# Gate biases folded into the input weights, and the attention tail's scaling moved to ScalarE, in a metaformer layer on eight cores

## The chip, the cores and the metric

The kernel runs on all 8 cores of one Trainium2 chip, one image of the batch on each core; the cores do not exchange data. The metric is the device time of the slowest core in microseconds (us). Engines are named as the profile names them: PE (TensorE; PEld is its weight load), DVE (VectorE), ACT (ScalarE), POOL (GpSimd), SP (SyncE, which issues most DMAs).

## The reference

For each image of 64x64 positions (4096 tokens) with C = 256 channels:

```
n = layernorm(x)
q, k, v = relu(n Wq + bq), relu(n Wk + bk), relu(n Wv + bv)      # 32 columns each
x = x + relu(softmax(q k^T) v Wo + bo)
xi, xf, xg, xo = layernorm(x) U_* + b_*                          # 256 columns each
for t in 0..4095:                                                # a recurrence over the tokens
    i, o = sigmoid(xi + h V_i), sigmoid(xo + h V_o);  g = tanh(xg + h V_c)
    c = h*c + i*g;   h = o*tanh(c)
out = x + h at every t
```

The forget gate f is computed by the reference and not used. Both layer norms have no weights, so a normalised token has a mean of zero over its 256 channels.

## The kernel before

**Tiling.** The 4096 tokens stand as 32 tiles ("units" u) of 128. The attention of a unit goes over the 4096 keys in 8 chunks of 512, and each chunk is a "slot" (u, c). The order on every engine is written out by hand: each engine runs its own `slot(u, c)` in order, and two tables (`WHEN` for the tile pipeline, `STEP` for the recurrence) say in which slot of a unit each small step stands. Instructions of different engines meet only at semaphores, and within an engine's queue everything waits behind the instruction ahead.

**Attention.** In a slot PE makes 4 score products (L1124), one product for a later tile's row maximum ("peak", L1111, read by DVE's `chunk_max` L546, two banks in turn), and two times 4 products that mix the values (L1135, L1143). ACT takes the exponential of a chunk (`probs`, L928), POOL makes the low half of it (`probs_lo`, L376), and PE mixes a chunk two slots after its score. The scores alternate between two banks, so score c+1 waits for the exponential of chunk c-1.

**Tail of a tile.** One bank, `misc`, is shared in turn by small steps of a tile: the transposed mix (L1150), the output projection `project_out` (L1158, 257 columns: the softmax's sum and 256 channels), the turned maxima `turn_max` (L1117), the turned normalised tokens `turn_tokens` (L1164). `misc_free` makes each wait until the one before it has been read. After `project_out`, DVE takes the reciprocal of the sum (`rsum`, L631), scales and clips 256 columns in the bank (L633) and adds them to the token (`x_all`, L637); the last of these hands the bank back. Then DVE makes the token's statistics, POOL its inverse root and shift (L361, L365, L369), ACT the normalised token `l_n` (L941) and its high half `l_hi` (L945), DVE the low half `l_lo` (L648).

**Recurrence.** The sequence is cut into 64 segments that run side by side, each of 48 warm-up steps and 64 steps (112 in all, a column per segment); a flag checks at the end that they agree. Steps 0 to 57 run inside the attention loop from unit 3 on, two to a unit (slots 2 and 6 hold the products with the state, L1199); steps 58 to 111 run after it (L1192 for the inputs of two steps at once, L1253, L1270 and L1292 for the state). Three gates of 256 make six areas of 128 outputs. In half precision with a high and a low part, an area's input takes 2x3 products (`U_hi` with `l_hi` and `l_lo`, `U_lo` with `l_hi`), and one more with `ones2` and `bias_parts` that adds the bias: 7 an area (`PRODUCTS`), 42 a step, dealt over three slots by `GATE_INPUTS` (L1216). A step of the recurrence then goes PE products, ACT tanh of the gates (L958), DVE `i_g`, `two_c`, ACT tanh of the cell (L977), DVE `h_hi`, PE again.

**Setup.** Units 0 to 2 have no recurrence yet; there DVE scales and splits the weights of the recurrence and the biases (L464 to L506), with ACT's `high_V` and `high_U` (L892, L893, L899, L900). Before the loop stands a front part over 8 groups of tiles that makes keys, queries, values and the first tile's maxima; its last step on DVE is `maximum(0)`, after which PE turns the maxima and the loop begins.

## Time and profile before

| what | us |
|---|---|
| median of 3 runs | 597.01 (593.53 to 649.33) |
| the profiled execution | 595.53 |
| its span, slowest core (core 5) | 593.6 |
| spans of the 8 cores | 589.8 to 593.6 |
| PE, DVE, ACT, POOL busy | 521.8 (88%), 485.7 (82%), 345.2 (58%), 333.8 (56%) |
| attention loop without recurrence (units 0 to 2) | about 72 to 110 |
| attention loop with recurrence (units 3 to 31) | about 110 to 451 |
| recurrence alone | about 451 to 586 |

The span is the profiled execution from the first to the last instruction. In a timeline a row is a start, a length, engine, line, operation and tiles; "[0.58 <-DVE x_all L637]" is idle time before it and what ended it. A matmul's length includes its way through the array (0.19 us for one of 64 columns), while the next one starts 0.03 us later, so the cost of a matmul on a busy PE is read from the starts. Buffer numbers are left out of names (`ones2` reads `ones`, bank7 reads `bank`).

### The profile page before, as it was taken

How to read it: one execution, taken by the hardware profiler on the slowest of the kernel's cores; microseconds unless marked ns; L12 is line 12 of the kernel's file. 1: busy time of each engine (PE TensorE's matmuls, PEld its weight loads, DVE VectorE, ACT ScalarE, POOL GpSimd, SP SyncE). 2: the span in 40 equal slices, each digit the busy share in tenths (PEclk: the TensorE clock that was granted, in tenths of full speed). 3: DMA queues.
4: the chain of work that ended last, by engine and by line, in shares of the span. 5: the costliest groups of instructions: out<-in, count | busy, mean ns of one | idle time of the engine just before them, and what ended most of it. 6: DMA issues, size and time to landing. Idle time of an engine off the chain costs nothing.

```text
span 593.6 us, 27703 instructions; the slowest of 8 cores (589.8 to 593.6 us)
## 1 busy us (share of the span) xinstructions
PE 521.8 (88%) x11543; PEld 459.1 (77%) x11543; DVE 485.7 (82%) x1834; ACT 345.2 (58%) x879; POOL 333.8 (56%) x404
## 2 busy tenths in 40 slices
PE   0498667889999999999999999999998999999993
PEld 0365345778888888888888888888887999999993
DVE  1887598888888888888888888899876788888885
ACT  0589456656666666666666666666664344444442
POOL 7255456977877887787778778877883000000000
PEclk9999877999999999999999999999999999999997
DMA  6920000000000000000000000000000121111111
GB/s 120 223 74 2 2 1 1 2 4 4 2 4 3 3 4 3 3 3 4 4 4 2 4 4 2 4 4 2 4 4 3 41 56 33 33 30 30 31 30 29
DMA packets 12817, 12.15 MB, mean 20 GB/s; under 512 B 2705, under 2 KB 12690, under 8 KB 12690
## 3 DMA queue, kind: packets, MB, share of 16 engines
q1 hardware_dynamic: 12258, 10.33, 7.7%
q8 instruction: 93, 1.52, 1.0%
q14 instruction: 34, 0.28, 0.2%
q10 hardware_dynamic: 432, 0.02, 0.0%
HBM read 6.15 MB, written 4.19 MB: 17 GB/s over the span
## 4 chain that ended last, share of the span: by engine, by line
PE 61%; DVE 25%; ACT 4%; issue 4%; POOL 1%; DVEq 0%; POOLq 0%; ACTq 0%
DVE chunk_max L546 12%; PE bank L1199 10%; PE bank L1192 10%; PE bank L1124 7%; PE bank L1111 7%; PE bank L1216 6%; PE bank L1270 6%; PE bank L1135 3%; PE bank L1292 3%; DVE bank L633 2%; PE bank L1143 2%; PE bank L1054 2%; DVE x_all L637 2%; PE bank L1117 2%; PE bank L1164 1%
## 5 line engine op out<-in xcount | busy, mean ns | idle before, releaser
L376 POOL TENSOR_TENSOR probs_lo<-probs 128x512 f16<-128x512 f32 x256 | 259.9, 1041 | 75.9 <-ACT probs L928 75.8
L546 DVE TENSOR_REDUCE chunk_max<-bank 128x1 f32<-128x512 f32 x256 | 175.6, 688 | 34.1 <-PE bank L1111 33.9
L928 ACT ACTIVATE probs<-bank 128x512 f32<-128x512 f32 x256 | 148.5, 594 | 24.6 <-PE bank L1124 23.5
L1111 PE MATMUL bank<-keys,queries 128*128 128x512 f16 x256 | 100.3, 393 | 4.7 <-POOL queries L325 3.1
L1124 PE MATMUL bank<-queries,keys 128*128 128x128 f16 x1024 | 100.8, 222 | 1.4 <-ACT queries L922 1.4
L1216 PE MATMUL bank<-l_hi,U_lo 128*128 128x64 f16 x696 | 84.3, 193 | 0.0
L1216 PE MATMUL bank<-l_hi,U_hi 128*128 128x64 f16 x696 | 84.2, 193 | 0.0
L1216 PE MATMUL bank<-l_lo,U_hi 128*128 128x64 f16 x696 | 84.2, 193 | 0.0
L1216 PEld LDWEIGHTS bank<-l_hi,U_hi 128*128 128x128 f16 x696 | 64.4, 98 | 19.9
L1135 PE MATMUL bank<-vals,probs 128*128 128x66 f16 x1024 | 75.2, 196 | 1.5 <-ACT mix_q L932 1.5
L1124 PEld LDWEIGHTS bank<-queries,keys 128*128 128x128 f16 x1024 | 64.6, 99 | 3.5 <-ACT queries L922 2.2
L1216 PE MATMUL bank<-ones,bias_parts 128*128 128x64 f16 x348 | 67.2, 193 | 0.0
L1143 PE MATMUL bank<-vals,probs_lo 128*128 128x33 f16 x1024 | 65.2, 178 | 0.0
L1216 PEld LDWEIGHTS bank<-l_hi,U_lo 128*128 128x128 f16 x696 | 64.5, 98 | 0.0
L1216 PEld LDWEIGHTS bank<-l_lo,U_hi 128*128 128x128 f16 x696 | 64.5, 98 | 0.0
L1192 PE MATMUL bank<-l_hi,U_lo 128*128 128x128 f16 x324 | 63.9, 219 | 0.0
L1192 PE MATMUL bank<-l_lo,U_hi 128*128 128x128 f16 x324 | 62.6, 219 | 0.0
L1192 PE MATMUL bank<-l_hi,U_hi 128*128 128x128 f16 x324 | 62.6, 219 | 0.0
L1135 PEld LDWEIGHTS bank<-vals,probs 128*128 128x128 bf16 x1024 | 53.5, 100 | 5.5 <-ACT mix_q L932 2.0
L963 ACT ACTIVATE t_all<-bank 128x128 f32<-128x128 f32 x100 | 22.4, 277 | 57.9 <-PE bank L1270 57.9
L1199 PEld LDWEIGHTS bank<-h_hi,V_lo 128*128 128x128 f16 x696 | 43.7, 98 | 6.9 <-DVE h_hi L731 6.9
L1199 PE MATMUL bank<-h_hi,V_lo 128*128 128x64 f16 x696 | 48.6, 193 | 0.4 <-DVE h_hi L731 0.4
(216 smaller groups left out, 1554.8 us busy)
## 6 DMA issues: line engine op xcount, KB each, us to landing
x_all<-in_x_dram SPq DMA_DIRECT2D x16, 256.0 KB, 9.3
out_dram<-y_out SPq DMA_DIRECT2D x64, 64.0 KB, 2.1
V_raw<-in_L_ffn_V_i_dram SPq DMA_DIRECT2D x1, 256.0 KB, 8.6
U_raw<-in_L_ffn_U_i_dram SPq DMA_DIRECT2D x1, 256.0 KB, 8.0
V_raw<-in_L_ffn_V_c_dram SPq DMA_DIRECT2D x1, 256.0 KB, 7.4
U_raw<-in_L_ffn_U_c_dram SPq DMA_DIRECT2D x1, 256.0 KB, 7.3
V_raw<-in_L_ffn_V_o_dram SPq DMA_DIRECT2D x1, 256.0 KB, 6.5
U_raw<-in_L_ffn_U_o_dram SPq DMA_DIRECT2D x1, 256.0 KB, 6.4
```

Of the source, the lines that this page charges most:

```text
L376: pool.tensor_tensor(probs_lo[:, k % PARTS, :], probs[:, k % FULL, :], probs_top[:, k % FULL, :], ALU.subtract).then_inc(low_done, 1)
L546: V.tensor_reduce(chunk_max[:, c:c + 1], peak_bank(u, c)[:, :], AX.X, ALU.max).then_inc(peak_read, 1)
L928: A.activation(probs[:, k % FULL, :], score_ps[k % 2][:, :], ACT.Exp, bias=LN_SHIFT, scale=score_scale).then_inc(exp_done, 1)
L963: A.activation(t_ig[:, :].rearrange("p (g k b) -> p g k b", g=2, k=KC)[:, :, k, :], z.rearrange("p (g b) -> p g b", g=2), ACT.Tanh, scale= ...
L1111: E.matmul(peak_bank(u, c)[:, :], queries[:, u * P:(u + 1) * P], keys[:, c * CH:(c + 1) * CH], start=True, stop=True).then_inc(peak_scored, 1)
L1124: last = E.matmul(score_ps[c % 2][:, j * P:(j + 1) * P], keys[:, c * CH + j * P:c * CH + (j + 1) * P], queries[:, u * P:(u + 1) * P], star ...
L1135: E.matmul(mix_ps[:, 0:2 * VW], probs_top[:, k % FULL, part], vals[:, t, :], start=t == 0, stop=False, skip_group_check=True)
L1143: last = E.matmul(mix_ps[:, 0:VW], probs_lo[:, k % PARTS, part], vals[:, t, 0:VW], start=False, stop=t == TILES - 1, skip_group_check=True)
L1192: E.matmul(area, a, b, start=k in (0, IG) or halved and k == PRODUCTS, stop=False, skip_group_check=True)
L1199: return E.matmul(z_step[n % 2][:, j * SEGS:(j + 1) * SEGS], w[:, c, j * P:(j + 1) * P], h[:, c, :], start=False, stop=False, skip_group_c ...
L1216: E.matmul(z_step[n % 2][:, j * SEGS:(j + 1) * SEGS], a, b, start=k == 0, stop=False, skip_group_check=True)
L1270: return E.matmul(half_area(m, j)[:, n % PER, :], w[:, c, j * P:(j + 1) * P], h[:, c, :], start=False, stop=False, skip_group_check=True)
```

## The change

Two things are changed.

1. **Tail of a tile.** DVE still takes the reciprocal (`row_sums`, slot 4). ACT now scales and clips the 256 columns out of the bank into an SBUF tile `attn` (`attended_scaled`, slot 5, ahead of that slot's exponential), and the bank is free after that instead of after DVE's addition. DVE adds `attn` to the token as before.
2. **Biases.** The product with `ones2` is gone: 6 products an area, 36 a step. The tokens' halves now hold the token plus 1 (`TOKEN_SHIFT`), and the input weights are made to have a zero mean over the channels with bias/256 added to each: since the normalised token sums to zero, the product is the same plus the bias. PE computes minus the means of `U_raw` (`input_means`, fp32, before the last peaks of the front part), DVE adds them and scales the biases (`centre_inputs`, just ahead of `maximum(0)`), and DVE scales the weights and adds the biases (`scaled_U`, three times in the setup) where ACT did it. The setup of `bias_parts` and `ones2` is gone.

```diff
-    WHEN = {... 'project': 4, 'attended': 4, ...}
+    WHEN = {... 'project': 4, 'row_sums': 4, 'attended': 5, ...}
-    GATE_INPUTS = ((-1, 0, 14), (0, 14, 28), (1, 28, 42))
+    GATE_INPUTS = ((-1, 0, 12), (0, 12, 24), (1, 24, 36))
...
+            def centre_inputs():
+                dve.wait_ge(means_ready, 1)
+                first_two = U_raw[:, :, 0:2, :].rearrange("p k g n -> p k (g n)")
+                V.tensor_tensor(first_two, z_step[0][:, :].unsqueeze(1).broadcast_to((P, KC, 2 * C)), first_two, ALU.add)
+                V.tensor_tensor(U_raw[:, :, 2, :], z_step[1][:, 0:C].unsqueeze(1).broadcast_to((P, KC, C)), U_raw[:, :, 2, :], ALU.add)
+                for g, half in enumerate(halves):
+                    last = V.tensor_scalar(bias_raw[:, g, :], bias_raw[:, g, :], half * Z / C / TOKEN_SHIFT, None, ALU.mult)
+                link(last)
...
-            def scale_bias():
-                dve.wait_ge(ident_ready, 5)
-                V.tensor_scalar(ones2[:, :], ones2[:, :], ones_by[:, :], None, ALU.mult)
-                for g, half in enumerate(halves):
-                    last = V.tensor_scalar(bias_raw[:, g, :], bias_raw[:, g, :], b_by[0:HALF, :], half, ALU.mult, ALU.mult)
-                link(last)
-            def split_bias():
-                bias = bias_raw[:, :, :].rearrange("p g n -> p (g n)")
-                low = slice(HALF // 2, HALF)
-                link(V.tensor_copy(bias_parts[0:HALF, :], bias))
-                V.tensor_tensor(bias_parts[low, :], bias[low, :], bias_parts[low, :], ALU.subtract)
+            def scaled_U(g):
+                dve.wait_ge(low_parts_done, g + 2)
+                bias = bias_raw[:, g, :].unsqueeze(1).broadcast_to((P, KC, C))
+                V.scalar_tensor_tensor(scaled_part(3 + g), U_raw[:, :, g, :], U_by[:, g:g + 1], bias, ALU.mult, ALU.add).then_inc(U_scaled, 1)
...
+                if t == 9:
+                    centre_inputs()
...
-            def attended_scaled(a):
+            def row_sums(a):
                 dve.wait_ge(projected, a + 1)
-                V.reciprocal(rsum[:, :], misc[:, 0:1]).then_inc(tail_chain, 1)
-                dve.wait_ge(tail_chain, 2 * a + 1)
-                V.tensor_scalar(misc[:, 1:C + 1], misc[:, 1:C + 1], rsum[:, :], 0.0, ALU.mult, ALU.max).then_inc(tail_chain, 1)
+                V.reciprocal(rsum[:, :], misc[:, 0:1]).then_inc(rsum_ready, 1)
             def attended_added(a):
-                dve.wait_ge(tail_chain, 2 * a + 2)
-                V.tensor_tensor(x_all[:, a, :], misc[:, 1:C + 1], x_all[:, a, :], ALU.add).then_inc(t_ready, 1)
+                dve.wait_ge(attended, a + 1)
+                V.tensor_tensor(x_all[:, a, :], attn[:, :], x_all[:, a, :], ALU.add).then_inc(t_ready, 1)
...
             def high_U(g):
...
-                A.activation(U_hi[:, :, g * C:(g + 1) * C], U_raw[:, :, g, :], ACT.Copy, scale=U_by[:, g:g + 1])
-                A.activation(scaled_part(3 + g), U_raw[:, :, g, :], ACT.Copy, scale=U_by[:, g:g + 1]).then_inc(U_high, 1)
+                act.wait_ge(U_scaled, g + 1)
+                A.activation(U_hi[:, :, g * C:(g + 1) * C], scaled_part(3 + g), ACT.Copy).then_inc(U_high, 1)
...
+            def attended_scaled(a):
+                act.wait_ge(rsum_ready, a + 1)
+                wait(act, t_ready, a)
+                A.activation(attn[:, :], misc[:, 1:C + 1], ACT.Relu, scale=rsum[:, :]).then_inc(attended, 1)
...
                 for a in token_at("copy_turned", u, c):
                     copy_turned(a)
+                for a in token_at("attended", u, c):
+                    attended_scaled(a)
                 exp_full(u, c)
...
             def project_out(a):
                 pe.wait_ge(mix_ready, a + 1)
-                misc_free(t_ready, a + 1)
+                misc_free(attended, a + 1)
...
-            PRODUCTS = 1 + 3 * KC
+            PRODUCTS = 3 * KC
...
-                    if n == 0:
-                        a, b = bias_parts[:, w], ones2[:, :]
-                    else:
-                        c, part = divmod(n - 1, 3)
+                    c, part = divmod(n, 3)
...
+            def input_means():
+                pe.wait_ge(l_loaded, 16 * 9)
+                pe.wait_ge(ident_ready, 4)
+                for gates, area in ((slice(0, 2), z_step[0][:, 0:2 * C]), (slice(2, 3), z_step[1][:, 0:C])):
+                    for c in range(KC):
+                        last = E.matmul(area, mean_of[:, :], U_raw[:, c, gates, :].rearrange("p g n -> p (g n)"),
+                                        start=c == 0, stop=c == KC - 1)
+                last.then_inc(means_ready, 1)
```

Where the steps stand on the engines, before and after (the lines of the changed kernel have other numbers). First ACT in slots 4 to 7 of a unit in the middle of the loop, before:

```order
L936 ACTIVATE mix_t<-bank 66x128
L928 ACTIVATE probs<-bank 128x512 x2
L977 ACTIVATE bank<-two_c 128x128
L928 ACTIVATE probs<-bank 128x512
L922 ACTIVATE queries<-bank 32x128
L928 ACTIVATE probs<-bank 128x512
L958 ACTIVATE t_all<-bank 128x384
```

and in the changed kernel:

```order
L923 ACTIVATE mix_t<-bank 66x128
L915 ACTIVATE probs<-bank 128x512
L928 ACTIVATE attn<-bank,rsum 128x256
L915 ACTIVATE probs<-bank 128x512
L969 ACTIVATE bank<-two_c 128x128
L915 ACTIVATE probs<-bank 128x512
L909 ACTIVATE queries<-bank 32x128
L915 ACTIVATE probs<-bank 128x512
```

The new step stands between the exponentials of chunks 4 and 5: chunk 5, the cell's tanh and chunks 6 and 7 are now behind it. Next DVE in the same slots, before:

```order
L546 TENSOR_REDUCE chunk_max<-bank 128x1
L662 TENSOR_TENSOR two_c<-bank,hc 128x128
L631 RECIPROCAL rsum<-bank 128x1
L633 TENSOR_SCALAR bank<-bank,rsum 128x256
L546 TENSOR_REDUCE chunk_max<-bank 128x1
L637 TENSOR_TENSOR x_all<-bank,x_all 128x256
L731 SCALAR_TENSOR_TENSOR h_hi<-t_all,bank 128x128
```

and in the changed kernel:

```order
L539 TENSOR_REDUCE chunk_max<-bank 128x1
L651 TENSOR_TENSOR two_c<-bank,hc 128x128
L622 RECIPROCAL rsum<-bank 128x1
L539 TENSOR_REDUCE chunk_max<-bank 128x1
L626 TENSOR_TENSOR x_all<-attn,x_all 128x256
L720 SCALAR_TENSOR_TENSOR h_hi<-t_all,bank 128x128
```

One instruction is gone, the rest stand as they stood. Last, DVE at the end of the front part, in the changed kernel (before, rows 2 to 4 were not there):

```order
L539 TENSOR_REDUCE chunk_max<-bank 128x1 x2
L466 TENSOR_TENSOR U_raw<-bank,U_raw 128x2x512
L467 TENSOR_TENSOR U_raw<-bank,U_raw 128x2x256
L469 TENSOR_SCALAR bias_raw<-bias_raw 128x256 x3
L543 TENSOR_REDUCE neg_max<-chunk_max 128x1
L547 TENSOR_SCALAR max_cols<-neg_max 128x1
```

The five new instructions stand between the last peak of the front part and the maximum that the loop's first turn waits for.

## Rows read from the trace of the kernel before

**Rows 1.** Timeline of PE in one unit (start, length, engine, line, operation, idle before).

```profile
300.09 0.19 PE L1216 MATMUL bank<-ones,bias_parts 128*128 128x64 f16 x1
...
300.50 0.29 PE L1135 MATMUL bank<-vals,probs 128*128 128x66 f16 x4
...
302.31 0.20 PE L1199 MATMUL bank<-h_hi,V_lo 128*128 128x64 f16 x1
...
304.07 0.38 PE L1111 MATMUL bank<-keys,queries 128*128 128x512 f16 x1
...
305.48 0.62 PE L1158 MATMUL bank<-Wo_x,mix_t 66*128 66x257 f32 x2
...
307.55 0.25 PE L1143 MATMUL bank<-vals,probs_lo 128*128 128x33 f16 x4
308.38 0.30 PE L1117 MATMUL bank<-ident,max_cols 128*128 128x128 f32 x1 [0.58 <-DVE x_all L637]
...
308.96 0.19 PE L1199 MATMUL bank<-h_hi,V_lo 128*128 128x64 f16 x1
...
320.04 0.30 PE L1117 MATMUL bank<-ident,max_cols 128*128 128x128 f32 x1 [0.58 <-DVE x_all L637]
```

**Rows 2.** Groups by line: count, busy us, mean ns, idle before.

```profile
L1216 PE MATMUL bank<-ones,bias_parts 128*128 128x64 f16 x348 | 67.2, 193 | 0.0
...
L633 DVE TENSOR_SCALAR bank<-bank,rsum 128x256 f32<-128x256 f32 x32 | 15.8, 493 | 1.1
...
L941 ACT ACTIVATE l_n<-x_all,l_shift,l_rstd 128x256 f32<-128x256 f32 x32 | 19.0, 595 | 2.8 <-POOL l_shift L369 2.8
...
L945 ACT ACTIVATE l_hi<-bank 128x256 f16<-128x256 f32 x32 | 12.3, 385 | 18.7 <-PE bank L1164 18.7
```

**Rows 3.** Timeline of DVE in the same unit.

```profile
301.37 0.69 DVE L546 TENSOR_REDUCE chunk_max<-bank 128x1 f32<-128x512 f32 x1 [0.19 <-PE bank L1111]
301.98 0.28 DVE L731 SCALAR_TENSOR_TENSOR h_hi<-t_all,bank 128x128 f16<-128x128 f32 x1
...
306.61 0.16 DVE L631 RECIPROCAL rsum<-bank 128x1 f32<-128x1 f32 x1
...
308.15 0.28 DVE L731 SCALAR_TENSOR_TENSOR h_hi<-t_all,bank 128x128 f16<-128x128 f32 x1
```

**Rows 4.** Timeline of ACT in unit 30 and the start of unit 31.

```profile
433.48 1.07 ACT L928 ACTIVATE probs<-bank 128x512 f32<-128x512 f32 x2
...
439.57 0.60 ACT L941 ACTIVATE l_n<-x_all,l_shift,l_rstd 128x256 f32<-128x256 f32 x1 [0.31 <-POOL l_shift L369]
440.08 0.26 ACT L977 ACTIVATE bank<-two_c 128x128 f32<-128x128 f32 x1
```

**Rows 5.** Timeline of POOL over the same time.

```profile
434.14 4.04 POOL L376 TENSOR_TENSOR probs_lo<-probs 128x512 f16<-128x512 f32 x4 [1.46 <-ACT probs L928]
...
439.27 0.26 POOL L369 TENSOR_SCALAR l_shift<-l_mv,l_rstd 128x1 f32<-128x1 f32 x1
```

**Rows 6.** Timeline of DVE in the setup of units 0 and 1.

```profile
91.65 1.66 DVE L489 TENSOR_SCALAR bias_raw<-bias_raw,b_by 64x256 f32<-64x256 f32 x3
...
95.72 0.95 DVE L496 TENSOR_TENSOR bias_parts<-bias_raw,bias_parts 32x768 f16<-32x768 f32 x1
```

**Rows 7.** Timeline of PE: the front part's last peak, the end of unit 1.

```profile
69.88 0.58 PE L1111 MATMUL bank<-keys,queries 128*128 128x512 f16 x1 [3.08 <-POOL queries L325]
...
99.86 0.45 PE L1117 MATMUL bank<-ident,max_cols 128*128 128x128 f32 x1 [2.44 <-DVE x_all L637]
```

**Rows 8.** Chain of waits in the recurrence alone (start, length, what).

```profile
521.04 0.70 PE bank L1270 x24
...
525.85 0.70 PE bank L1270 x24
```

**Rows 9.** Timeline of PE: the last two steps of the recurrence.

```profile
580.95 0.19 PE L1270 MATMUL bank<-h_hi,V_lo 128*128 128x64 f16 x1
...
583.25 0.20 PE L1270 MATMUL bank<-h_hi,V_lo 128*128 128x64 f16 x1 [0.82 <-DVE h_hi L696]
```

More of the change, by code:

```diff
@@ L58, in metaformer_layer @@
     HIGH_V_AT, HIGH_U_AT = ((0, 1), (0, 4), (0, 6)), ((1, 1), (1, 2), (1, 3))
+    TOKEN_SHIFT = 1.0
     LEAD = 4
-    WHEN = {'copy_mix': 2, 'turn_mix': 3, 'copy_turned': 4, 'project': 4, 'attended': 4, 'stats': 6, 'roots': 7, 'norm': 9, 'turn_tokens': 10, 'high': 11, 'low': 10, 'turn_max': 6, 'row': 6, 'added': 5, 'root': 7, 'shifted': 7}
+    WHEN = {'copy_mix': 2, 'turn_mix': 3, 'copy_turned': 4, 'project': 4, 'row_sums': 4, 'attended': 5, 'stats': 6, 'roots': 7, 'norm': 9, 'turn_tokens': 10, 'high': 11, 'low': 10, 'turn_max': 6, 'row': 6, 'added': 5, 'root': 7, 'shifted': 7}
     STEP = {'state': 2, 'gates': 3, 'cell': 3, 'tanh': 5, 'hidden': 5, 'cell_sum': 4, 'hidden_lo': 5, 'state_lo': 2, 'state_o': 2}
-    GATE_INPUTS = ((-1, 0, 14), (0, 14, 28), (1, 28, 42))
+    GATE_INPUTS = ((-1, 0, 12), (0, 12, 24), (1, 24, 36))
     x_halves = x.rearrange("b h w c -> (b h w) c").rearrange("(g t j) c -> j g t c", j=PER, t=TILES)
@@ L104, in metaformer_layer @@
         bn_seen = sb("bn_seen", [P, 1])
-        peaks, l_peaks = sb("peaks", [P, 6]), sb("l_peaks", [P, 4])
+        peaks, l_peaks = sb("peaks", [P, 6]), sb("l_peaks", [P, 3])
         top_col, top_row = sb("top_col", [6, 1]), sb("top_row", [6, P])
@@ L110, in metaformer_layer @@
             sb("W_by", [P, 1]), sb("W_back", [P, 1]), sb("qkv_by", [P, 3]), sb("proj_by", [P, 3]), sb("score_by", [P, 1]))
-        span, inv_r, r_pow = sb("span", [P, 2]), sb("inv_r", [P, 2]), sb("r_pow", [P, 2])
+        span, inv_r = sb("span", [P, 1]), sb("inv_r", [P, 1])
         U_by = sb("U_by", [P, 3])
-        b_by, var_by, ones_by = (sb(name, [P, 1]) for name in ("b_by", "var_by", "ones_by"))
+        var_by = sb("var_by", [P, 1])
         x_all = sb("x_all", [P, TILES, C])
@@ L133, in metaformer_layer @@
         rsum = sb("rsum", [P, 1])
+        attn = sb("attn", [P, C])
         l_n = sb("l_n", [P, C])
@@ L332, in _ @@
             pool.memset(max_cols[:, :], 0.0)
-            pool.memset(ones2[:, :], 0.0).then_inc(ident_ready, 1)
+            pool.memset(mean_of[:, :], -1.0 / C).then_inc(ident_ready, 1)
             pool.wait_ge(ident_ready, 4)
-            for r in range(0, HALF, HALF // 2):
-                pool.memset(ones2[r:r + 1, :], 1.0)
-            pool.memset(bias_parts[HALF:P, :], 0.0).then_inc(ident_ready, 1)
-            pool.wait_ge(ident_ready, 5)
             pool.memset(queries[QK:P, :], 0.0)
@@ L528, in recurrence_setup @@
                     low_V(1)
+                    scaled_U(0)
                 if (u, c) == (0, 7):
                     low_V(2)
+                    scaled_U(1)
                 if (u, c) == (1, 1):
-                    scale_bias()
                     low_U(0)
-                if (u, c) == (1, 3):
-                    split_bias()
+                    scaled_U(2)
+                if (u, c) == (1, 4):
+                    low_U(1)
                 if (u, c) == (1, 6):
-                    low_U(1)
+                    low_U(2)
                 if (u, c) == (1, 7):
                     first_state()
-                if (u, c) == (2, 1):
-                    low_U(2)
             def read_peak(u, c):
@@ L647, in token_low @@
                 dve.wait_ge(l_hi_done, a + 1)
-                V.tensor_tensor(l_lo[:, :, a * P:(a + 1) * P], misc[:, 0:C].rearrange("p (k n) -> p k n", k=KC),
-                                l_hi[:, :, a * P:(a + 1) * P], ALU.subtract).then_inc(l_lo_done, 1)
+                V.scalar_tensor_tensor(l_lo[:, :, a * P:(a + 1) * P], misc[:, 0:C].rearrange("p (k n) -> p k n", k=KC), TOKEN_SHIFT,
+                                       l_hi[:, :, a * P:(a + 1) * P], ALU.add, ALU.subtract).then_inc(l_lo_done, 1)
             def input_gate(sig, n, kept=False):
@@ L769, in slot @@
                     cell_sum(first, n, True)
-                for a in token_at("attended", u, c):
-                    attended_scaled(a)
+                for a in token_at("row_sums", u, c):
+                    row_sums(a)
                 for a in token_at("added", u, c):
@@ L945, in token_high @@
                 A.activation(l_hi[:, :, a * P:(a + 1) * P], misc[:, 0:C].rearrange("p (k n) -> p k n", k=KC),
-                             ACT.Copy).then_inc(l_hi_done, 1)
+                             ACT.Identity, bias=TOKEN_SHIFT).then_inc(l_hi_done, 1)
             def gates(sig, n, m):
@@ L1023, in _ @@
                     cell_tanh(first, n)
+                if n == KEPT:
+                    attended_scaled(TILES - 1)
                 if n == KEPT + 1:
```

58 lines of the change are left out of this document (22 added, 36 removed).

## Prediction, before the result was known

> **What bounds the kernel now.** I read the busy shares by stage first, then one unit of the loop on every engine. The kernel is three stretches: up to about 110 us a front part and setup, then the attention loop with the recurrence, then the recurrence alone.
>
> In the loop the pattern repeats exactly: PE's turn of the maxima stands at 308.38 and again at 320.04 [rows 1], so a unit takes 11.66 us, and there are 28 such periods between the turn of unit 2 and that of unit 30. PE is the bound with one hole: it waits 0.58 us at the turn for DVE's addition `x_all`, which hands the shared bank back [rows 1]. By the starts it is more: the four small products before it begin at 307.55 [rows 1] and take about 0.1 together, so without the wait the turn would stand at 307.65, 0.73 us earlier. The rest of the unit PE runs back to back. DVE trails PE: its maximum of a peak waits for PE (0.19 us at 301.37 [rows 3]), and PE's state products in slot 2 start at 302.31 [rows 1], right after DVE's `h_hi` of 301.98 with 0.28 us [rows 3]. So that place has no slack at all, and the one at the turn hides whatever would be late behind it.
>
> In the recurrence alone two steps take 525.85 - 521.04 = 4.81 us [rows 8], 2.405 a step, PE without a gap. The dependent chain of one step, from its first state product round to the next, is seen bare in the last steps, where no inputs fill PE: 583.25 - 580.95 = 2.30 us, with 0.82 us idle before the second [rows 9]. PE is ahead of that chain by 0.1 us a step only.
>
> **What goes and what comes, part by part.**
>
> *Bias products.* The 14 input products of a slot start at 300.09 and the next work at 300.50 [rows 1]: 0.41 / 14 = 0.029 us each. In the loop 348 go [rows 2], 12 a unit, 0.35 us a unit. Alone, PE's unit would shrink from 11.66 - 0.73 = 10.93 to 10.58 us. Afterwards 27 pairs of steps lose 6 each, 162 of twice the columns, so 0.058 each, 0.35 us for two steps.
>
> *The bank handed back by ScalarE.* A new ACT instruction of 128x256 with one scale per partition. The trace has none; the row from the same bank without it takes 385 ns, one from SBUF with two per-partition operands 595 ns [rows 2]. I take the middle, 0.49 us, with both as ends, since it has one such operand of the two. DVE's 493 ns [rows 2] go. ACT is busy 58%, so throughput is no question; its queue is. The rule that speaks against the move: the Trainium skill, page "ScalarE: Activation LUTs", section "Rules for kernel authors", gives relu and mul to VectorE and budgets about 0.3 us plus 0.83 ns an element for an ACTIVATE. That would be an estimate of 0.51 us here against my 0.49; the loop below would be 0.02 us longer by it.
>
> *What is late next.* First, at the turn: the state products at 308.96 [rows 1] need `h_hi` of 308.15 [rows 3], and by slot 2 (301.98 to 302.31) PE follows its start by 0.33 us, so they could start at 308.48: of the 0.73 us only 0.48 can be had there unless DVE gets earlier. Second, and longer, a new loop through the new step. It goes: PE's peak product of slot 3 at 304.07 [rows 1], DVE's `rsum` at 306.61 [rows 3], 2.54 us. From there 0.16 for the reciprocal and 0.04 for the hand-over (POOL's shift ends at 439.53 and ACT starts at 439.57 [rows 4, 5]), then 0.40 until ACT takes the next (0.49 less the 0.09 by which neighbours overlap; two of 0.6 take 1.07 [rows 4]): the exponential of chunk 5 starts 0.60 after `rsum`. It stood right behind chunk 4 before; now it waits for the reciprocal. POOL's `probs_lo` starts 0.66 after the exponential (433.48 to 434.14 [rows 4, 5]). From POOL's first of four to the shift is 439.27 - 434.14 = 5.13 us [rows 5]; chunk 5 is the second, so less 1.01: 4.12. Shift to ACT's `l_n` 0.30, to the tanh 0.51 (439.57, 440.08 [rows 4]), to `h_hi` 0.29 (the tanh's 0.26 and a hand-over), to PE's state products of slot 2 0.33. From these to the peak of slot 3 is 304.07 - 302.31 = 1.76 us [rows 1], with no bias product in it. The sum: 2.54 + 0.60 + 0.66 + 4.12 + 0.30 + 0.51 + 0.29 + 0.33 + 1.76 = 11.11 us. This is longer than PE's own 10.58 and than what DVE's path through both `h_hi` gives (about 10.95, my estimate: 10.58, plus 0.73 - 0.48 = 0.25 at the turn, plus 0.12 at slot 2, where the two products that slot 1 loses only make PE wait). So a unit takes 11.1 us: 0.55 saved, times 28 = **-15.4 us**. The ends 385 and 595 ns move the loop by -0.10 and +0.10, that is by 2.9 us in all.
>
> *Last two units.* Units 30 and 31 have no further peaks to read and already run on POOL's side of that loop: ACT waits 0.31 us for the shift [rows 4]. There the exponential behind the new step costs what PE saves and up to 0.5 us more each: **+1.0 us**.
>
> *Front and setup.* PE's means are 1536 fp32 columns; 257 take at most 0.62 us [rows 1], so at most 3.7, about 2.7 by the start of the next instruction; PE stands idle 3.08 us before its last peak [rows 7], which hides them or all but 0.6. DVE's centring is in front of everything: two additions of 1024 and 512 elements at 0.69 us for 512 [rows 3], nearly 2, and three scalings, 1.66 for three like them [rows 6]: +3.5. Gone from DVE in units 0 and 1: 1.66 and 0.95 [rows 6], two more passes over 768 columns at about 0.9 each, and half a dozen small ones like 0.16 [rows 3]: -5.3. New there: three `scaled_U` of 512 elements, +1.9. Sum 0. At the turns of units 1 and 2 PE waits for `x_all`, 2.44 us in unit 1 [rows 7]; that wait shrinks by about 0.75 each (chunk maximum and addition no longer ahead, the exponential of chunk 5 instead). Together **-1.5 us**, give or take 2. The bias rows now go to 128 partitions instead of 64, long before they are read: nothing.
>
> *Recurrence alone.* PE's 4.81 for two steps would be 4.46, but the chain allows no less than 2 x 2.30 = 4.60: 0.21 saved for two steps, 4.1 us over the 39 steps of this kind. The nine steps before them also turn one output tile each, so PE stands farther from the chain and two steps save 0.34: 1.5. Together **-5.6 us** of the 9.4 that the products cost. DVE's row sum and addition of the last tile merely change engine: nothing.
>
> Sum: -15.4 + 1.0 - 1.5 - 5.6 = -21.5. Against the profiled execution's 595.53 us that is **574 us**. The median of the runs shown, 597.01, stands 0.25% above that execution, which changes no verdict.
>
> **The rivals.**
>
> *A. All of it comes through.* If the exponential of chunk 5 were not late (POOL catching up) and DVE's path gave way, PE would be the bound: 0.35 + 0.73 = 1.08 a unit, 30 us, and up to 9.4 us afterwards: 595.5 - 30 - 1.5 - 9.4 = 555. For it: PE is the busiest engine. Against it: slot 2's products already start right behind `h_hi`. A half-way case, where only the POOL side of the loop is shorter than I add up, gives DVE's 10.95: 28 x 0.71 = 20, or 569.5, and lies in my forecast. Chance of less than 564: 0.10.
>
> *B. The wait only moves, and nothing is gained in the loop.* ACT's in-order queue is the mechanism: if the scale and clip holds it 1.0 us instead of 0.49, or the reciprocal comes 0.5 us later, the new loop is again 11.66. Then 595.5 - 1.5 - 5.6 + 1 = 589. For it: the loop as added up is only 0.55 us below the old period. Against it: no row of ACT with 256 columns is above 0.6 us. The rule of the Trainium skill quoted above ("ScalarE: Activation LUTs", "Rules for kernel authors") speaks for this one: it would have the step stay on VectorE. Chance of 582 to 600: 0.12.
>
> *C. Slower.* The same place, further on: score 7 on PE waits for the exponential of chunk 5, as do the tanh and exponentials behind it. If the row sum reached ACT, or ACT finished, 1.2 us later than I have it, a unit would take 12.3 us and the whole 595.5 + 0.65 x 28 - 6 = 607.6 us. It decides from a period of 12.3 on. Nothing on DVE ahead of `rsum` gets longer, so I give it 0.04.
>
> *D. It does not do what it says.* The order shows the products gone and the bank's release moved, so only the final check of the segments could: if the shifted tokens made it fail, the whole recurrence would run again one segment after the other, many times 600 us. 0.01, inside "slower".
>
> **How the numbers follow.** The forecast (units of 10.95 to 11.25 us) has 0.73, own range 566 to 580: its lower end is DVE's period with a better front, its upper end the 595 ns end, a front that costs 2 and a period of 11.25. A has 0.10, B 0.12, C and D 0.05. The range that leaves 2 in 10 out goes from 563 to 584. A verdict needs 2%, about what a measurement of this kernel tells from no change; below 585.1 is faster: forecast, A and the lower part of B, 0.87. The rest of B is "same", 0.08, and C with D slower, 0.05.
>
> **What would show it.** In the changed profile: the turn of the maxima without a wait for `x_all`, and periods between turns near 11.1 us; ACT idle before `attn` until `rsum`; the exponential of chunk 5 about 0.6 us after `rsum`; POOL contiguous from there to the shift; PE's remaining idle at the state products, ended by `h_hi`; after the loop 4.60 us for two steps, with PE idle and ended by `h_hi`; five DVE instructions of about 3.5 us ahead of the first maximum. Periods of 10.6 us would make A right and my loop wrong; periods of 11.6 with PE waiting at score 7 would make B right.

## The result, and where the time went

The changed kernel takes 585.54 us (median of 4 runs, 585.32 to 586.05), the kernel before in the same job 595.61 us (median of 4, 593.53 to 649.33). The run of 649.33 us was in a slower state of the chip and is left out of the ratio, which is 0.9843, with a 95% interval of 0.9817 to 0.9868: 1.6% faster, where 3.6% was forecast, and above the range of 563 to 584. By the bound of 2% it counts as no change.

The page of the changed kernel, span and busy shares (slowest core: 7):

```profile
span 583.7 us, 26720 instructions; the slowest of 8 cores (579.0 to 583.7 us)
...
PE 518.9 (89%) x11041; PEld 441.7 (76%) x11041; DVE 476.4 (82%) x1798; ACT 346.9 (59%) x908; POOL 338.7 (58%) x401
```

PE has only 2.9 us less to do by this list, though 510 products went (348 in the loop, 162 after it) and the means brought 8: a matmul's row counts its way through the array, which overlaps its neighbours. So the stages are compared by PE's turns of the maxima, on the slowest core of each kernel (core 5 before, core 7 after):

| stretch | before | after | difference | predicted |
|---|---|---|---|---|
| start to DVE's last `keys` of the front part | 66.85 | 66.27 | -0.6 | 0 |
| from there to the first turn of maxima | 5.04 | 7.16 | +2.1 | +3.5 |
| to the turn from which the loop was counted (110.30; now 109.70) | 38.41 | 36.27 | -2.1 | -4.9 |
| 28 periods of the loop | 325.43 | 316.19 | -9.2 | -15.4 |
| last turn to the end of the span | 157.87 | 157.81 | -0.1 | -4.6 |
| sum | 593.6 | 583.7 | -9.9 | -21.4 |

The first line is no effect of the change. It differs by up to 5 us between the cores of one execution (62.3 to 66.9 before, 61.0 to 66.3 after), and which core is slowest follows from it; the second line is the same within 0.12 us on all eight cores of each kernel. The middle lines of other cores agree: the median of the third goes from 38.9 to 36.6, and the fourth is 325.4 to 325.6 on every core before and 316.1 to 316.4 after.

**The loop.** PE, timeline of one unit, the answer to [rows 1]:

```profile
301.38 0.31 PE L1113 MATMUL bank<-ident,max_cols 128*128 128x128 f32 x1
...
307.48 0.20 PE L1192 MATMUL bank<-h_hi,V_lo 128*128 128x64 f16 x1 [0.27 <-DVE h_hi L720]
...
309.25 0.38 PE L1107 MATMUL bank<-keys,queries 128*128 128x512 f16 x1
...
312.65 0.31 PE L1113 MATMUL bank<-ident,max_cols 128*128 128x128 f32 x1
```

The turn waits for nothing now; the period is 312.65 - 301.38 = 11.27 us. What PE still waits for is `h_hi`, as the forecast had it. The other engines over the chain that was added up, from POOL's chunk 5 in one unit to POOL's chunk 5 in the next (compare [rows 3 to 5]):

```profile
301.61 0.41 DVE L626 TENSOR_TENSOR x_all<-attn,x_all 128x256 f32<-128x256 f32 x1
301.74 3.18 POOL L373 TENSOR_TENSOR probs_lo<-probs 128x512 f16<-128x512 f32 x3 [1.01 <-ACT probs L915]
...
304.81 0.29 DVE L645 SCALAR_TENSOR_TENSOR bank<-t_all 128x128 f32<-128x128 f32 x1
304.90 0.40 POOL L358 TENSOR_SCALAR l_rstd<-l_mv,eps,var_by 128x1 f32<-128x1 f32 x1
...
306.05 0.26 POOL L366 TENSOR_SCALAR l_shift<-l_mv,l_rstd 128x1 f32<-128x1 f32 x1
...
306.34 0.60 ACT L933 ACTIVATE l_n<-x_all,l_shift,l_rstd 128x256 f32<-128x256 f32 x1 [0.74 <-POOL l_shift L366]
306.85 0.26 ACT L969 ACTIVATE bank<-two_c 128x128 f32<-128x128 f32 x1
...
307.14 0.29 DVE L720 SCALAR_TENSOR_TENSOR h_hi<-t_all,bank 128x128 f16<-128x128 f32 x1 [0.21 <-ACT bank L969]
...
311.78 0.16 DVE L622 RECIPROCAL rsum<-bank 128x1 f32<-128x1 f32 x1
311.98 0.47 ACT L928 ACTIVATE attn<-bank,rsum 128x256 f32<-128x256 f32 x1 [1.09 <-DVE rsum L622]
312.35 0.59 ACT L915 ACTIVATE probs<-bank 128x512 f32<-128x512 f32 x1
...
313.01 1.18 POOL L373 TENSOR_TENSOR probs_lo<-probs 128x512 f16<-128x512 f32 x1 [1.01 <-ACT probs L915]
```

Every hand-over of the forecast's loop is there, each waiting for the one named. Measured in the forecast's order: peak to `rsum` 311.78 - 309.25 = 2.53 (2.54), `rsum` to exponential 0.57 (0.60), to POOL 0.66 (0.66), POOL's chunk 5 to the shift 306.05 - 301.74 = 4.31 (**4.12**), 0.29 (0.30), 0.51 (0.51), 0.29 (0.29), 0.34 (0.33), 309.25 - 307.48 = 1.77 (1.76). The sum is 11.27, the period. Only POOL's term is off: its three operations take 3.18 instead of 3.03, and `l_rstd` 0.40 instead of 0.34 (it now stands beside DVE's `i_g`, L645, whose inputs both lie in SBUF).

**The recurrence alone.** The chain of waits, two steps, the answer to [rows 8]:

```profile
505.27 0.95 PE bank L1185 x17
506.22 0.83 PE bank L1260 x24
507.05 0.35 PE bank L1282 x12
507.40 1.21 PE bank L1185 x19
508.61 0.82 PE bank L1260 x24
...
510.04 0.95 PE bank L1185 x17
```

510.04 - 505.27 = 4.77 us for two steps, where it was 4.81 and 4.60 was forecast. The input products of two steps are 17 + 19 instead of 20 + 22, but what they left is taken up by the state products (L1260 x24), 0.83 us instead of 0.70: they now start before all their operands are there, and PE waits a little inside the group.

### The profile page after: what moved, and what is told of

It reads as the page before. It is cut to its first block, busy times and chain, and to the rows that moved or that the text cites. A ratio compares the mean times of both kernels' runs of the same rounds, so it can differ in the third digit from the quotient of the medians.

```text
span 583.7 us, 26720 instructions; the slowest of 8 cores (579.0 to 583.7 us)
## 1 busy us (share of the span) xinstructions
PE 518.9 (89%) x11041; PEld 441.7 (76%) x11041; DVE 476.4 (82%) x1798; ACT 346.9 (59%) x908; POOL 338.7 (58%) x401
## 4 chain that ended last, share of the span: by engine, by line
PE 72%; DVE 10%; ACT 7%; issue 5%; POOL 4%; DMA 2%; ACTq 1%; DVEq 0%; POOLq 0%
PE bank L1192 11%; PE bank L1206 9%; PE bank L1185 9%; PE bank L1120 8%; PE bank L1107 7%; PE bank L1260 7%; PE bank L1131 5%; PE bank L1139 3%; PE bank L1282 3%; POOL probs_lo L373 2%; DVE chunk_max L539 2%; PE bank L1050 2%; PE bank L1154 2%; DMA bqk_raw<-in_L_conv_bk_dram 2%; ACT g_n L893 2%
## 5 line engine op out<-in xcount | busy, mean ns | idle before, releaser
L373 POOL TENSOR_TENSOR probs_lo<-probs 128x512 f16<-128x512 f32 x256 | 264.2, 1057 | 63.2 <-ACT probs L915 62.8
L915 ACT ACTIVATE probs<-bank 128x512 f32<-128x512 f32 x256 | 151.0, 592 | 19.1 <-PE bank L1120 18.1
L1206 PE MATMUL bank<-l_hi,U_lo 128*128 128x64 f16 x696 | 79.2, 193 | 0.0
L1206 PE MATMUL bank<-l_lo,U_hi 128*128 128x64 f16 x696 | 79.2, 193 | 0.0
L1206 PE MATMUL bank<-l_hi,U_hi 128*128 128x64 f16 x696 | 79.2, 193 | 0.0
L1120 PEld LDWEIGHTS bank<-queries,keys 128*128 128x128 f16 x1024 | 61.1, 98 | 9.2 <-ACT probs L915 6.4
L1185 PE MATMUL bank<-l_hi,U_hi 128*128 128x128 f16 x324 | 58.4, 220 | 0.0
L1185 PE MATMUL bank<-l_hi,U_lo 128*128 128x128 f16 x324 | 58.1, 219 | 0.0
L1185 PE MATMUL bank<-l_lo,U_hi 128*128 128x128 f16 x324 | 58.1, 219 | 0.0
L1192 PE MATMUL bank<-h_hi,V_hi 128*128 128x64 f16 x696 | 48.4, 193 | 0.0
```

Source lines behind the costliest of these rows:

```text
L373: pool.tensor_tensor(probs_lo[:, k % PARTS, :], probs[:, k % FULL, :], probs_top[:, k % FULL, :], ALU.subtract).then_inc(low_done, 1)
L915: A.activation(probs[:, k % FULL, :], score_ps[k % 2][:, :], ACT.Exp, bias=LN_SHIFT, scale=score_scale).then_inc(exp_done, 1)
L1120: last = E.matmul(score_ps[c % 2][:, j * P:(j + 1) * P], keys[:, c * CH + j * P:c * CH + (j + 1) * P], queries[:, u * P:(u + 1) * P], star ...
L1185: E.matmul(area, a, b, start=k in (0, IG) or halved and k == PRODUCTS, stop=False, skip_group_check=True)
L1192: return E.matmul(z_step[n % 2][:, j * SEGS:(j + 1) * SEGS], w[:, c, j * P:(j + 1) * P], h[:, c, :], start=False, stop=False, skip_group_c ...
L1206: E.matmul(z_step[n % 2][:, j * SEGS:(j + 1) * SEGS], a, b, start=k == 0, stop=False, skip_group_check=True)
```

## The experiments

Eight kernels ran, in two jobs of four; the kernel before took 593.75 us (median of 13) in the first and 594.77 (median of 7) in the second. The theory to be tested: in the loop the forecast chain holds and POOL's operations are stretched by DVE's addition, whose two inputs now both lie in SBUF; in the recurrence the bare chain was read too short.

### e1: only the biases folded

Changed kernel, with the tail of the tile on DVE as before:

```diff
+                dve.wait_ge(rsum_ready, a + 1)
+                V.tensor_scalar(misc[:, 1:C + 1], misc[:, 1:C + 1], rsum[:, :], 0.0, ALU.mult, ALU.max).then_inc(attended, 1)
...
-                V.tensor_tensor(x_all[:, a, :], attn[:, :], x_all[:, a, :], ALU.add).then_inc(t_ready, 1)
+                V.tensor_tensor(x_all[:, a, :], misc[:, 1:C + 1], x_all[:, a, :], ALU.add).then_inc(t_ready, 1)
...
-                for a in token_at("attended", u, c):
-                    attended_scaled(a)
                 exp_full(u, c)
...
-                misc_free(attended, a + 1)
+                misc_free(t_ready, a + 1)
```

> The changed kernel with the tail of a tile as it was before: DVE scales and clips in the bank and hands it back after its addition; only the biases are folded. Loop theory (a unit lasts as long as the longest chain of dependent work that comes back to itself, and PE's own work is not it): with the bank released by the addition that chain is peak of slot 3, DVE up to the addition 4.31 us, from the turn of the maxima to the state products of slot 2 5.59 - 0.12 (the bias products of slots 7 and 0; those of slot 1 only make PE wait for h_hi), and 1.76 back: 11.54 us a unit instead of 11.66, so 3.4 us in the loop, 0.6 in the front, about 1.4 afterwards: near 590 us. Rival (PE is the bound, every product counts): 0.35 us a unit and 4 to 9 us afterwards, 578 to 583 us.

Measured: 591.42 us, ratio 0.9956 (0.9939 to 0.9973), period 11.53 us. So of the 0.39 us that a period lost in the change, 0.13 comes from the products, as the loop's theory has it, and the rival's 578 to 583 us falls. DVE's addition reads the bank here, and POOL's three operations beside it take 3.04 us:

```profile
304.91 3.04 POOL L373 TENSOR_TENSOR probs_lo<-probs 128x512 f16<-128x512 f32 x3 [1.28 <-ACT probs L917]
...
306.93 0.41 DVE L628 TENSOR_TENSOR x_all<-bank,x_all 128x256 f32<-128x256 f32 x1
```

### e2: only the tail moved to ScalarE

The kernel before, its bias products kept, with the new tail (`row_sums`, `attended_scaled`, `attended_added` as in the change).

> The kernel before with the tail of the changed one: ACT scales and clips into SBUF ahead of the exponential of chunk 5 and hands the bank back; all bias products stay. Loop theory: the chain through rsum, the new step, the exponential of chunk 5, POOL, the token's shift, l_n, tanh, h_hi has no bias product in it, so units last 11.27 us as in the changed kernel, and the time is the changed kernel's within 1.5 us: 584 to 587 us; the recurrence alone keeps 2.405 us a step. Rival (both parts add up, each with its share): about 590 us, units of 11.4 to 11.5 us.

Measured: 586.92 us, ratio 0.9879 (0.9848 to 0.991), period 11.39 to 11.40 us. The period misses the theory's 11.27 by 0.12 and is about the rival's 11.4 to 11.5: the two parts' gains, 0.13 (e1) and 0.27, do add up to the change's 0.39. The rival's mechanism does not follow from that. In this trace each term of the loop is that of the changed kernel within 0.01 us, but for POOL's from chunk 5 to the shift, 4.42 instead of 4.31, and no bias product stands in the loop. The time lies within 584 to 587, which says little, since e2 also lacks the work of the centring. Addition and POOL's group start together, and the group takes 3.29:

```profile
301.50 0.42 DVE L632 TENSOR_TENSOR x_all<-attn,x_all 128x256 f32<-128x256 f32 x1
301.51 3.29 POOL L377 TENSOR_TENSOR probs_lo<-probs 128x512 f16<-128x512 f32 x3 [0.96 <-PE bank L1148]
```

This part alone takes 1.2% off, most of what the whole change does.

### e3: the exponential ahead of the scale and clip

```diff
+                exp_full(u, c)
                 for a in token_at("attended", u, c):
                     attended_scaled(a)
-                exp_full(u, c)
```

> The changed kernel with two ACT steps exchanged in slot 5 of a unit: the exponential of chunk 5 first, then scale and clip. The exponential no longer waits for the row sum; the new step starts when it did, since it waits for the row sum anyway. Loop theory: the chain through POOL is broken, what is left is DVE's path through h_hi in slots 6 and 2, 10.95 to 11.05 us a unit: about 578 us. Rival (something else, such as POOL's own rate or PE, sets 11.27): no change, 585.5 us.

Measured: **573.44 us**, ratio 0.9653 (0.9616 to 0.9691), period 10.97 us. By the ratios that is 1.9% below the changed kernel, for the order of two ScalarE instructions: the exponential of chunk 5 no longer waits for the reciprocal, POOL gets it earlier, and the forecast's long loop is cut at its second hand-over. What is left is 10.97, near the 10.95 that the forecast estimated for the path through DVE. The trace points there too: `h_hi` stands 0.70 us behind the tanh instead of 0.29, right behind a reduction on DVE. No run shows that this path alone sets the 10.97. The kernel came out below the 578 expected. Of the 12.1 us between the two profiled spans (583.7 and 571.6) 9.6 lie in the 28 periods, 0.9 in setup and end, and 1.5 in inputs that arrived earlier, which is chance. The addition also ends as POOL's group starts, which stays at 2.04 for two:

```profile
304.83 0.41 DVE L626 TENSOR_TENSOR x_all<-attn,x_all 128x256 f32<-128x256 f32 x1
...
305.17 2.04 POOL L373 TENSOR_TENSOR probs_lo<-probs 128x512 f16<-128x512 f32 x2 [0.22 <-ACT probs L915]
```

This version beats both kernels and is the one to use.

### e4: in e3, the addition behind the hidden state

```diff
-                for a in token_at("added", u, c):
-                    attended_added(a)
                 for n in step_at("hidden", u, c):
                     kept_hidden(n)
                 for n in step_at("hidden_lo", u, c):
                     kept_low(n)
+                for a in token_at("added", u, c):
+                    attended_added(a)
```

> As the run before, and in slot 5 DVE adds the attention to the token after the recurrence's hidden state instead of ahead of it, so that h_hi starts 0.33 us earlier. Loop theory: the stall at the state products of slot 6 goes, about 0.12 us at slot 2 stays, 10.7 us a unit: about 570 us. Rival (the token's statistics, now later, hold POOL and with it l_n): 11.0 us or more, no faster than the run before.

Measured: 575.37 us, ratio 0.9682 (0.9651 to 0.9713), period 10.99 us. The theory's 10.7 is missed, the rival was right. From tanh to `h_hi` it is 0.29 us instead of 0.70, but the statistics come late, POOL waits for them, and its shift stands 0.43 us farther behind its chunk 5 than in e3. The addition now begins inside POOL's first operation and takes 0.73 us, and POOL's second is longer too:

```profile
307.12 0.73 DVE L626 TENSOR_TENSOR x_all<-attn,x_all 128x256 f32<-128x256 f32 x1
```

```profile
306.54 2.22 POOL L373 TENSOR_TENSOR probs_lo<-probs 128x512 f16<-128x512 f32 x2 [0.22 <-ACT probs L915]
309.17 0.34 POOL L358 TENSOR_SCALAR l_rstd<-l_mv,eps,var_by 128x1 f32<-128x1 f32 x1 [0.42 <-DVE l_mv L633]
```

### e5: in the changed kernel, the addition ahead of POOL's chunk 5

```diff
+                for a in token_at("added", u, c):
+                    attended_added(a)
                 for tile, k in peak_of(u, c):
                     read_peak(tile, k)
...
-                for a in token_at("added", u, c):
-                    attended_added(a)
```

> The changed kernel with one move on VectorE: in the slot of chunk 5 the addition x_all <- attn, x_all stands ahead of the reduction of chunk 5's bank, so it runs from about attn's end and is over by the time GpSimd starts probs_lo of chunk 5 (in the changed kernel the addition starts before GpSimd's operation ends its first fifth and the two overlap). Theory 'the addition's two SBUF inputs hold GpSimd': the three probs_lo from chunk 5 on take 3.04 us together instead of 3.18, the unit's period comes to 11.10 to 11.15 us instead of 11.27, and the kernel to about 581.5 us (579.5 to 583). Rival 'the 0.16 us has another cause' (GpSimd's later start, or ScalarE's position): GpSimd's group keeps 3.18 and the period 11.27 or more, 585 to 588 us, the more because the reduction of bank 5 is now 0.4 us later and TensorE's next peak product may wait for its bank.

Measured: 581.68 us, ratio 0.978 (0.9761 to 0.9799), period 11.18 us. The addition is over when POOL starts, and POOL's group is back at 3.04:

```profile
310.71 0.43 DVE L626 TENSOR_TENSOR x_all<-attn,x_all 128x256 f32<-128x256 f32 x1 [0.54 <-ACT attn L928]
...
311.25 3.04 POOL L373 TENSOR_TENSOR probs_lo<-probs 128x512 f16<-128x512 f32 x3 [1.02 <-ACT probs L915]
```

So the stretch is caused by the overlap with that addition. The time lies in the expected range, the period does not: it fell by 0.09 us instead of 0.12 to 0.17. POOL's chunk 5 to the shift takes 4.10 us instead of 4.31, 0.21 less, and 0.12 came back between the tanh and `h_hi` (0.41 instead of 0.29), which now stands right behind a reduction on DVE.

### e6: a third of the inputs left out in the recurrence alone

```diff
                     c, part = divmod(n, 3)
+                    if part == 2:
+                        continue
```

> The changed kernel with a third of the input products left out in the part in which the recurrence runs alone: the products of U_lo with l_hi (so the last of the segments' steps are computed with U_hi alone). TensorE loses 12 of 36 input products a step there, some 0.3 us of its work a step. Theory 'the step is a chain of dependent operations through both halves and h_lo, 2.385 us long before and after, and TensorE only had to fit in': the step stays at 2.38 to 2.39 us and the time at 584.5 to 586 us. Rival 'the bare chain is 2.30 us, as the prediction had it, and what lies above is input products in its way': the step falls to 2.30 to 2.33 us and the time to 581 to 583 us.

In this kernel, and in e7 and e8, what is left out made the segments disagree, so the whole recurrence ran again segment after segment (14,261, 14,909 and 14,822 us). Their times say nothing of the part left out, and they are read by the trace of the stretch before that. ACT, core 5:

```profile
502.49 0.45 ACT L955 ACTIVATE t_all<-bank 128x128 f32<-128x128 f32 x2 [1.11 <-PE bank L1262]
...
504.88 0.45 ACT L955 ACTIVATE t_all<-bank 128x128 f32<-128x128 f32 x2 [1.11 <-PE bank L1262]
```

The step is 2.39 us with a third of the input products gone, here and on the five other cores whose granted clock was 1.00 in this stretch: these products are not in the way. The bare chain is 2.39 us, not 2.30.

### e7: the products with the low half left out of the gates

```diff
-                        part(j, c, V_hi, h_hi)
+                        last = part(j, c, V_hi, h_hi)
+                        if c == 1 and j >= KC:
+                            last.then_inc(pair[j - KC][1].ig_ready, 1)
                 pe.wait_ge(first.h_lo_ready, n + 1)
-                for j in range(4):
-                    part(j, 0, V_hi, h_lo)
                 pe.wait_ge(second.h_lo_ready, n - FREE + 1)
-                for k, sig, count in pair:
-                    part(k, 1, V_hi, h_lo)
-                    part(KC + k, 1, V_hi, h_lo).then_inc(sig.ig_ready, 1)
```

The increments stand at the last products with `h_hi`, and both waits for `h_lo` behind them.

> The changed kernel with the four products V_hi with h_lo of each column half left out of the gates' state products in the recurrence alone (the output gate's keep theirs), so that ScalarE's tanh is released by the last product with h_hi; the waits for h_lo stand behind them. Theory 'the chain goes through the second half's h_hi and then through h_lo': h_hi to tanh becomes 0.65 to 0.75 us instead of 0.94, the step 2.15 to 2.25 us instead of 2.387, and 48 such steps bring the time to 577 to 580 us. Rival 'the step is bounded by the number of operations on VectorE or ScalarE, or by TensorE': it stays at 2.35 us or above, 583.5 to 586 us.

Read on core 3, whose granted clock was 1.00 in the loop and over these rows, as on cores 2, 4 and 5 (the page's own core had 0.81, and 2.40 us a step):

```profile
500.13 0.45 ACT L955 ACTIVATE t_all<-bank 128x128 f32<-128x128 f32 x2 [0.95 <-PE bank L1260]
...
502.29 0.45 ACT L955 ACTIVATE t_all<-bank 128x128 f32<-128x128 f32 x2 [0.87 <-PE bank L1260]
...
504.51 0.45 ACT L955 ACTIVATE t_all<-bank 128x128 f32<-128x128 f32 x2 [0.94 <-PE bank L1260]
```

Steps of 2.16 and 2.22 us, 0.2 less: the chain goes through `h_lo`, and no number of operations on VectorE or ScalarE, which is unchanged, holds the step at 2.39. PE has eight products a step less here, but twelve less in e6 gained nothing.

### e8: no centring of the input weights

```diff
-                if t == GROUPS:
-                    input_means()
...
-                dve.wait_ge(means_ready, 1)
-                first_two = U_raw[:, :, 0:2, :].rearrange("p k g n -> p k (g n)")
-                V.tensor_tensor(first_two, z_step[0][:, :].unsqueeze(1).broadcast_to((P, KC, 2 * C)), first_two, ALU.add)
-                V.tensor_tensor(U_raw[:, :, 2, :], z_step[1][:, 0:C].unsqueeze(1).broadcast_to((P, KC, C)), U_raw[:, :, 2, :], ALU.add)
+                dve.wait_ge(l_loaded, 16 * 9)
```

> The changed kernel without the means of the input weights: TensorE's four products with mean_of and VectorE's two additions to U_raw are left out (the biases' scaling stays), so that this part of the computation is missing. Theory 'the added work ahead of the first unit costs what the first turn of maxima shows, 73.43 against 71.89 us before': the first turn comes at 71.7 to 72.2 us and the time falls by 1.3 to 1.7 us, to about 584. Rival 'it costs the 3.5 us that the prediction took and something else gave 2 us back': the first turn comes at about 70 us and the time at 582.

The expectation compared the first turn's absolute place on the slowest cores, which moves with the inputs' arrival (67.2 to 71.6 us over this run's cores) and tells nothing. From DVE's last `keys` on, it is clean. Timeline of DVE in e8, core 4:

```profile
64.38 0.41 DVE L578 CAST keys<-g_kf 96x512 f16<-96x512 f32 x1
...
68.64 0.69 DVE L466 TENSOR_SCALAR bias_raw<-bias_raw 128x256 f32<-128x256 f32 x3
...
69.81 0.16 DVE L547 SCALAR_TENSOR_TENSOR max_cols<-neg_max,max_hi 128x1 f32<-128x1 f32 x1
```

The same of the changed kernel, core 7:

```profile
66.27 0.42 DVE L581 CAST keys<-g_kf 96x512 f16<-96x512 f32 x1
...
70.32 1.21 DVE L466 TENSOR_TENSOR U_raw<-bank,U_raw 128x1024 f32<-128x1024 f32 x1
71.45 0.68 DVE L467 TENSOR_TENSOR U_raw<-bank,U_raw 128x512 f32<-128x512 f32 x1
72.05 0.69 DVE L469 TENSOR_SCALAR bias_raw<-bias_raw 128x256 f32<-128x256 f32 x3
...
73.21 0.16 DVE L550 SCALAR_TENSOR_TENSOR max_cols<-neg_max,max_hi 128x1 f32<-128x1 f32 x1
```

The turn stands 5.64 us behind `keys` in e8 (5.48 on cores 1, 6 and 7), 7.16 in the changed kernel and 5.04 before: 1.5 us for means and additions, 0.6 for the three scalings, 2.1 together.

## Why the prediction was wrong, point by point

**The recurrence alone: the step that failed.** "The chain allows no less than 2 x 2.30 = 4.60" gave -5.6 us, and 1.4 came: between the first and the last tanh of the cell in this part lie 130.07 us (core 7) instead of 131.47 (core 5). The 2.30 was taken between two starts of state products in the last steps [rows 9]. The first of these, at 580.95, came after the last input product, about 0.1 us later than its `h_hi` allowed; by then the second half and `h_lo` were on their way, and it had 0.86 us to the tanh. The second, at 583.25 behind idle time, started as early as it could and had 0.95. A distance from a late start to an early one is shorter than a period. DVE and ACT of the kernel before at that place:

```profile
580.58 0.23 DVE L696 SCALAR_TENSOR_TENSOR h_hi<-t_all,t_c 128x64 f16<-128x64 f32 x1 [0.19 <-ACT t_c L968]
...
581.81 0.45 ACT L963 ACTIVATE t_all<-bank 128x128 f32<-128x128 f32 x2 [1.11 <-PE bank L1270]
...
582.97 0.23 DVE L696 SCALAR_TENSOR_TENSOR h_hi<-t_all,t_c 128x64 f16<-128x64 f32 x1 [0.19 <-ACT t_c L968]
...
584.20 0.45 ACT L963 ACTIVATE t_all<-bank 128x128 f32<-128x128 f32 x2 [1.11 <-PE bank L1270]
```

PE starts 0.37 us behind the first `h_hi` and 0.28 behind the second. Tanh to tanh, the steps of the kernel before already took 2.39 and 2.41 us:

```profile
524.11 0.45 ACT L963 ACTIVATE t_all<-bank 128x128 f32<-128x128 f32 x2 [1.11 <-PE bank L1270]
...
526.52 0.45 ACT L963 ACTIVATE t_all<-bank 128x128 f32<-128x128 f32 x2 [1.14 <-PE bank L1270]
...
528.91 0.45 ACT L963 ACTIVATE t_all<-bank 128x128 f32<-128x128 f32 x2 [1.11 <-PE bank L1270]
```

The wait before each tanh is the 1.11 us that e6 has with a third of the inputs gone, and e7 shortened it by cutting the chain: the chain was the bound before, and PE, though full, cost it 0.02 to 0.03 us in every second step (2.41 or 2.42 against 2.39) and 0.14 in a few early ones (2.53), of which the last 48 steps gave back 1.1 us. The last two units cost what they were given: from the last turn to the first of these tanhs it is 18.91 us instead of 17.87, +1.04, forecast +1.0. The other 0.3 us of the stretch lies behind the last tanh. Without this miss (4.2 us), or without the loop's (6.2 us), the time would have lain inside 563 to 584; it took both to leave it.

**The loop: mechanism right, one term mis-sized, and one count too generous.** The forecast chain is the one measured. POOL's 4.12 us was 4.31: with 0.03 less in the other terms 0.16 net a period, 4.5 us in 28. The time for the three operations was carried over from rows in which DVE's addition read the bank, without asking what the addition's new source would do to its neighbour. Of the rest, 1.05 us is that the 28 periods before were 325.43 us, not 28 x 11.66 = 326.5 (the last had 10.72), and 0.6 us that the 28 after were 316.19 us, not 28 x 11.27 = 315.56 (one had 11.91).

The overlap is shown by e2, e5 and e3: POOL 3.29 with the whole addition inside it, 3.18 with 0.28 of its 0.41 us inside, 3.04 with none. With the bank as a source POOL takes 3.04 though DVE adds beside it (e1). The Trainium skill has a rule for it (page "SBUF — State Buffer", section "SBUF: two separate sides"): GpSimd and VectorE share a pair of ports as an exclusive lock, which a VectorE operation with two SBUF inputs takes part in against a GpSimd operation that reads SBUF, and the loser is blocked. The traces agree that the addition's two SBUF inputs make the difference and that either side can lose. The block is shorter than the other's row: it runs from the other's start, and ends before its row does. Beside an addition of 0.41 us POOL lost 0.25 us when it began 0.01 later (e2), 0.14 when it began 0.13 later (the changed kernel) and nothing when it began 0.34 later (e3), so an estimate from these is that the addition holds POOL until about 0.27 us after its own start. The 0.06 us of `l_rstd`, beside 128 columns of `i_g`, fit this (it takes 0.34 where the two do not start together, in e1, e3, e4 and e5).

The other way round GpSimd comes first and VectorE waits. In the changed kernel's setup:

```profile
88.72 4.93 POOL L373 TENSOR_TENSOR probs_lo<-probs 128x512 f16<-128x512 f32 x4 [1.36 <-ACT probs L915]
89.02 1.30 DVE L489 SCALAR_TENSOR_TENSOR bank<-U_raw,U_by,bias_raw 128x512 f32<-128x512 f32 x1
...
94.08 1.04 POOL L373 TENSOR_TENSOR probs_lo<-probs 128x512 f16<-128x512 f32 x1 [0.43 <-PE bank L1139]
94.59 1.08 DVE L489 SCALAR_TENSOR_TENSOR bank<-U_raw,U_by,bias_raw 128x512 f32<-128x512 f32 x1
```

`scaled_U` ends 1.60 and 1.59 us after the start of the POOL operation that it falls into, though it began 0.30 and 0.51 us behind it, and POOL's four, beside two of them, take 4.93 us instead of 4.04.

**Front and setup.** The centring cost 2.1 us, not 3.5: the two additions take 1.21 and 0.68, near the 1.9 taken, but the three scalings take 0.69 together, not the 1.66 of [rows 6]. By the trace that row has a wait inside it. Here are its three instructions (shortest, median and longest in ns):

```profile
L489 DVE TENSOR_SCALAR bias_raw<-bias_raw,b_by x3: 339/339/1132, 91.6 to 93.0; 64x256 f32<-64x256 f32 x3
```

The first takes 1.13 us, beside a `probs_lo` of POOL that began 0.06 us before it, and the other two 0.34 each; in the front part POOL does nothing at that point, and the new ones take 0.28 and 0.29. From the first addition to the maximum it is 72.77 - 70.32 = 2.45 us, and the last peak was 0.2 us earlier than before. The setup gave 2.1 us instead of 4.9: `scaled_U` takes 1.20 us a piece instead of 0.63, with the waits for POOL shown above, and the passes over 768 columns that went were 0.95 and 0.54, not two at 0.9 beside the 0.95. By these rows that is the difference; no run takes the setup apart. Together 0 instead of -1.5, inside the "give or take 2".

**The rivals.** A falls: PE still waits for `h_hi`. B is not what happened either, though the time lies in its range of 582 to 600: ACT's `attn` takes 0.47 us, and the loop gained 0.39 a period. The Trainium skill's rule that was weighed there (page "ScalarE: Activation LUTs", section "Rules for kernel authors"), by which relu and multiplication belong on VectorE, would have kept a tail that costs 1.2% (e2). C didn't occur, but it was looked for in the right place: the exponential behind the new step costs 0.3 us a unit, and e3 takes it back. Of D e6 to e8 show the price, 14 ms.

The sum of the misses: loop +6.2, recurrence +4.2, behind its last tanh +0.3, front and setup +1.5, less 0.6 for the earlier inputs: 11.6, where 585.5 - 574 = 11.5.

## What to carry to other kernels

When an instruction is moved onto an in-order engine, ask first what it is put in front of: the change put a step that waits for a late reciprocal ahead of an exponential that was ready, and swapping the two was worth 1.9% of the time, more than the change's own 1.6%. Read a dependent chain's length between two like events on the same engine (tanh to tanh), over several steps, and never from a start that came late to one that came early; an engine that is full beside such a chain needn't be its bound. When an operand's home moves, price the neighbours' instructions again too, not only the one that reads it. Take the price of an instruction from single instructions with nothing beside them: a merged row of three hid a wait of 0.8 us in its first.

## What was not expected of the hardware

- An addition on VectorE with both inputs in SBUF and GpSimd's subtraction in SBUF hold each other up. Where they begin together or the addition first, GpSimd's group of three took 3.18 to 3.29 us instead of 3.04; where GpSimd had begun (e4), the addition took 0.73 instead of 0.41 and GpSimd's two 2.22 instead of 2.04. With one input in PSUM neither changed. What was lost shrinks with the distance of the two starts, and is nothing at 0.34 us.
- On VectorE a scaling of 128x256 fp32 by a constant takes 0.28 us, one of 64x256 with a factor per partition and a second operation 0.34, and 1.13 where it began 0.06 us behind an operation of GpSimd. `scaled_U` (128x512, factor per partition, a broadcast bias added) takes 1.08 to 1.30 us beside GpSimd, where a reduction of 512 columns takes 0.68.
- The cores of one execution reach the end of the front part up to 5 us apart, so stages are compared between events on the same core.
